# Softmax probabilities and mixed heads moved to ScalarE in a six-block, eight-core transformer kernel, with a new call order

## The edit

In both attentions the scaling by the reciprocal, one GpSimd instruction for a unit (four heads at once), becomes four ScalarE instructions, one for each head, with the head's reciprocal as the per-partition scale. The eviction of the mixed heads from PSUM goes from a VectorE copy to a ScalarE copy. The call lists of all engines and of the loads are given another order. Shown are all changed functions and three stretches of the lists; the others are permuted in the same manner.

```diff
@@ -607,10 +607,12 @@
             dve.wait_ge(self.s_p, u - 1)
         self.c.nc.vector.reciprocal(self.rinv[u % 2], self.total[u % 2]).then_inc(self.s_rinv, 1)
 
-    def pool_probs(self, pool, u):
-        pool.wait_ge(self.s_rinv, u + 1)
-        p = self.probs[u % 2]
-        self.c.nc.gpsimd.tensor_tensor(p, p, self.rinv[u % 2].unsqueeze(2).to_broadcast([P, 4, S]), ALU.mult).then_inc(self.s_p, 1)
+    def act_normed(self, act, u):
+        act.wait_ge(self.s_rinv, u + 1)
+        for i in range(4):
+            p = self.probs[u % 2][:, i, :]
+            ins = self.c.nc.scalar.activation(p, p, ACT.Copy, scale=self.rinv[u % 2][:, i:i + 1])
+        ins.then_inc(self.s_p, 1)
 
     def pe_transpose(self, pe, u):
         pe.wait_ge(self.s_p, u + 1)
@@ -643,11 +645,11 @@
                                           stop=True, skip_group_check=True)
         ins.then_inc(self.s_c, 1)
 
-    def dve_mix(self, dve, u):
-        dve.wait_ge(self.s_c, u + 1)
+    def act_mix(self, act, u):
+        act.wait_ge(self.s_c, u + 1)
         if u:
-            dve.wait_ge(self.s_o, u)
-        self.c.nc.vector.tensor_copy(self.mix, self.c.bank(self.C_BANK)).then_inc(self.s_cread, 1)
+            act.wait_ge(self.s_o, u)
+        self.c.nc.scalar.copy(self.mix, self.c.bank(self.C_BANK)).then_inc(self.s_cread, 1)
 
     def pe_project(self, pe, u):
         c, (b, n) = self.c, divmod(u, self.PARTS)
@@ -1425,10 +1427,12 @@
             dve.wait_ge(self.s_p, u)
         self.c.nc.vector.reciprocal(self.rinv, self.total).then_inc(self.s_rinv, 1)
 
-    def pool_probs(self, pool, u):
-        pool.wait_ge(self.s_rinv, u + 1)
-        p = self.probs[u % 2]
-        self.c.nc.gpsimd.tensor_tensor(p, p, self.rinv.unsqueeze(2).to_broadcast([P, REP, KEYS]), ALU.mult).then_inc(self.s_p, 1)
+    def act_normed(self, act, u):
+        act.wait_ge(self.s_rinv, u + 1)
+        for h in range(REP):
+            p = self.probs[u % 2][:, h, :]
+            ins = self.c.nc.scalar.activation(p, p, ACT.Copy, scale=self.rinv[:, h:h + 1])
+        ins.then_inc(self.s_p, 1)
 
     def pe_transpose(self, pe, u, i, ffn):
 
@@ the calls of GpSimd, the grouped-query stage @@
...
         gqa.pool_rotate(pool, 2)
-        gqa.pool_probs(pool, 0)
-        gqa.pool_probs(pool, 1)
+        gqa.pool_rotate(pool, 3)
+        ret.pool_rms(pool, 1)
+        c.norm_pow(pool, 1, 4)
         gqa.pool_rms(pool, 2)
         gqa.pool_rms(pool, 3)
-        ret.pool_rms(pool, 1)
-        gqa.pool_rotate(pool, 3)
-        c.norm_pow(pool, 1, 4)
-        gqa.pool_probs(pool, 2)
         gqa.pool_rotate(pool, 4)
         gqa.pool_keys(pool, 6)
-        gqa.pool_probs(pool, 3)
         gqa.pool_rms(pool, 4)
-        gqa.pool_rms(pool, 5)
+        moe.pool_router(pool)
         gqa.pool_rotate(pool, 5)
         gqa.pool_rotate(pool, 6)
-        moe.pool_router(pool)
-        gqa.pool_probs(pool, 4)
-        moe.pool_constants(pool)
+        gqa.pool_rms(pool, 5)
+        gqa.pool_rms(pool, 6)
         c.norm_pow(pool, 0, 5)
-        gqa.pool_rms(pool, 6)
         gqa.pool_rotate(pool, 7)
-        gqa.pool_probs(pool, 5)
         gqa.pool_rms(pool, 7)
@@ the calls of ScalarE, grouped-query units 2 to 5 @@
...
         gqa.act_exp(act, 3, 0)
         gqa.act_exp(act, 3, 1)
         gqa.act_queries(act, 4)
+        gqa.act_keys(act, 6, cross)
         gqa.act_probs(act, 2, 0)
         gqa.act_probs(act, 2, 1)
-        gqa.act_keys(act, 6, cross)
+        moe.act_weight(act, 8, cross)
         gqa.act_squares(act, 6, cross)
+        gqa.act_normed(act, 3)
+        gqa.act_mix(act, 2)
         gqa.act_queries(act, 5)
+        gqa.act_exp(act, 4, 0)
+        gqa.act_exp(act, 4, 1)
         gqa.act_probs(act, 3, 0)
         gqa.act_probs(act, 3, 1)
-        gqa.act_exp(act, 4, 0)
-        gqa.act_exp(act, 4, 1)
+        moe.act_weight(act, 9, cross)
+        gqa.act_normed(act, 4)
+        gqa.act_mix(act, 3)
+        moe.act_weight(act, 10, cross)
@@ the calls of VectorE, grouped-query units 3 to 6 @@
...
         gqa.dve_sums(dve, 5)
+        gqa.dve_reciprocal(dve, 3)
         gqa.dve_keys(dve, 6)
-        gqa.dve_mix(dve, 2)
         gqa.dve_rotate(dve, 6)
         gqa.dve_max(dve, 4)
+        gqa.dve_queries(dve, 5)
         gqa.dve_add(dve, 2)
-        gqa.dve_queries(dve, 5)
-        gqa.dve_sums(dve, 6)
-        gqa.dve_mix(dve, 3)
+        c.lo(dve, MOE + 6)
+        c.lo(dve, MOE + 7)
+        c.lo(dve, MOE + 8)
         gqa.dve_reciprocal(dve, 4)
         gqa.dve_max(dve, 5)
+        gqa.dve_sums(dve, 6)
+        c.lo(dve, MOE + 9)
         c.lo(dve, MOE + 10)
+        gqa.dve_queries(dve, 6)
         gqa.dve_add(dve, 3)
         c.norm_stats(dve, 0, 5)
-        gqa.dve_queries(dve, 6)
         c.norm_apply(dve, 0, 5)
...
```

More of the change, by code:

```diff
@@ L1747, in _ @@
+        c.load_piece(sp, FFN_IN)
+        ret.load_weights(sp)
+        c.load_piece(sp, FFN_IN + 3)
+        c.load_piece(sp, FFN_IN + 2)
+        c.load_piece(sp, FFN_IN + 1)
+        c.load_rows(sp)
+        c.load_piece(sp, GK)
+        c.load_piece(sp, WO[0])
+        c.load_piece(sp, GK_CTX)
         c.load_piece(sp, GV_CTX)
-        c.load_piece(sp, GK_CTX)
+        c.load_piece(sp, WO[3])
+        c.load_piece(sp, FFN_IN + 4)
         c.load_piece(sp, FFN_IN + 5)
-        c.load_piece(sp, GK)
@@ L1792, in _ @@
         ret.pool_distance(pool)
[L1793 to L1796, removed]
         ret.pool_zero(pool)
+        gqa.pool_keys(pool, 0)
+        c.norm_pow(pool, 0, 2)
         ret.pool_zero_values(pool, cross)
+        c.norm_pow(pool, 0, 3)
         ret.pool_vectors(pool)
[L1800 to L1803, removed]
@@ L1944, in _ @@
         ffn.pe_side(pe, 1, 0, 0, cross, ret)
+        ffn.pe_side(pe, 1, 1, 0, cross, ret)
         gqa.pe_job(pe, 3, cross, ffn)
-        ffn.pe_side(pe, 1, 1, 0, cross, ret)
         gqa.pe_x(pe, 0)
@@ L2092, in _ @@
-        ret.act_decay(act)
+        cross.act_exp(act, 1)
+        cross.act_normed(act, 0)
+        cross.act_normed(act, 1)
+        cross.act_queries(act, 3)
+        cross.act_job(act, 12)
+        cross.act_probs(act, 0)
+        cross.act_job(act, 13)
+        cross.act_exp(act, 2)
+        cross.act_mix(act, 0)
+        cross.act_probs(act, 1)
         c.hi(act, GK_CTX)
-        cross.act_exp(act, 2)
-        cross.act_probs(act, 1)
+        cross.act_queries(act, 4)
+        cross.act_exp(act, 3)
@@ L2096, in _ @@
+        c.hi(act, GV_CTX)
+        cross.act_normed(act, 2)
         cross.act_job(act, 15)
[L2097 to L2098 removed]
+        cross.act_mix(act, 1)
         c.hi(act, GK)
[L2100 removed]
+        cross.act_queries(act, 5)
         cross.act_probs(act, 2)
[L2102 to L2107 removed]
@@ L2108, in _ @@
-        cross.act_exp(act, 4)
+        cross.act_exp(act, 4)
+        cross.act_job(act, 14)
+        cross.act_normed(act, 3)
+        cross.act_mix(act, 2)
+        gqa.act_key_squares(act, 0)
+        cross.act_probs(act, 3)
+        cross.act_exp(act, 5)
+        cross.act_mix(act, 3)
+        c.hi(act, GV)
+        cross.act_normed(act, 4)
         gqa.act_weight(act, 0, cross)
-        cross.act_exp(act, 5)
         cross.act_probs(act, 4)
+        cross.act_normed(act, 5)
+        cross.act_queries(act, 6)
@@ L2124, in _ @@
+        ffn.act_linear(act, 0, 0)
         gqa.act_value(act, 1, cross)
         ffn.act_tanh(act, 0, 1)
+        cross.act_queries(act, 7)
+        ffn.act_linear(act, 0, 1)
         cross.act_exp(act, 6)
-        gqa.act_weight(act, 1, cross)
         ffn.act_round_out(act, 0)
-        gqa.act_weight(act, 2, cross)
+        cross.act_normed(act, 6)
+        gqa.act_key_squares(act, 2)
+        cross.act_mix(act, 5)
         ret.act_x(act, 0)
+        cross.act_probs(act, 6)
         cross.act_exp(act, 7)
@@ L2132, in _ @@
         ret.act_v(act, 0)
-        cross.act_probs(act, 6)
+        ret.act_decay(act)
         ret.act_qk(act, 0)
-        gqa.act_key_squares(act, 2)
+        cross.act_normed(act, 7)
+        cross.act_mix(act, 6)
+        gqa.act_weight(act, 1, cross)
         cross.act_probs(act, 7)
+        gqa.act_weight(act, 2, cross)
         gqa.act_weight(act, 3, cross)
+        cross.act_mix(act, 7)
         moe.act_weight(act, 0, cross)
+        ret.act_square(act, 0)
         moe.act_weight(act, 1, cross)
-        ret.act_square(act, 0)
@@ L2154, in _ @@
+        ffn.act_tanh(act, 1, 0)
+        gqa.act_x(act, 0)
+        moe.act_weight(act, 2, cross)
+        ffn.act_linear(act, 1, 0)
+        ffn.act_linear(act, 1, 1)
+        ffn.act_tanh(act, 1, 1)
+        gqa.act_key_squares(act, 4)
         gqa.act_squares(act, 0, cross)
-        ffn.act_tanh(act, 1, 1)
-        ffn.act_linear(act, 1, 1)
+        ffn.act_round_out(act, 1)
         gqa.act_keys(act, 4, cross)
-        ffn.act_round_out(act, 1)
-        gqa.act_value(act, 5, cross)
+        ret.act_x(act, 1)
@@ L2173, in _ @@
+        gqa.act_squares(act, 2, cross)
+        gqa.act_queries(act, 1)
+        gqa.act_exp(act, 0, 0)
+        gqa.act_exp(act, 0, 1)
```

(19 more changed lines are left out.)

488 lines of the change are left out of this document (220 added, 268 removed).

## The program it belongs to

```python
# block 2, cross attention, 16 heads of 128, 128 context keys
scores = jnp.einsum('bqhd,bkhd->bhqk', q, k)
attn = jax.nn.softmax(scores, axis=-1)
ctx = jnp.einsum('bhqk,bkhd->bqhd', attn, v).reshape(b, sq, H * HD)
return ctx @ Wo
...
# block 5, grouped-query attention, 16 heads on 4 key heads, 128 context + 128 own keys
scores = jnp.einsum('blhd,bmhd->bhlm', q, k_full) * scale + mask
probs = jax.nn.softmax(scores, axis=-1)
out = jnp.einsum('bhlm,bmhd->blhd', probs, v_full)
return out.reshape(B, L, NUM_HEADS * HEAD_DIM) @ wo
...
x = x + gated_linear_recurrence(layernorm(x))   # block 1
x = x + cross_attention(layernorm(x), ctx)      # block 2
x = x + fp8_feed_forward(layernorm(x))          # block 3
x = x + chunked_retention(layernorm(x))         # block 4
x = x + grouped_query_attention(layernorm(x), ctx)  # block 5
x = x + mixture_of_experts(layernorm(x))        # block 6, 16 experts and a shared one
```

## Baseline

| what | value |
| --- | --- |
| time, median of 3 runs | 260.85 us (260.43 to 261.53) |
| time of the profiled execution | 260.92 us |
| its span, slowest core (core 6) | 259.2 us |
| spans of the eight cores | 254.7 to 259.2 us |
| ScalarE busy | 143.8 us, 55% |
| GpSimd busy | 91.8 us, 35% |

### Profiler output for the unedited kernel

One profiled execution on the slowest core, in us unless ns is written; L12 is line 12 of the kernel. 1 busy time (PEld: TensorE's weight loads), 2 busy tenths in 40 slices (PEclk: granted clock), 3 DMA queues, 4 the chain that ended last, 5 costly groups with the idle time before them and its releaser, 6 DMA issues.

```text
span 259.2 us, 5353 instructions; the slowest of 8 cores (254.7 to 259.2 us)
## 1 busy us (share of the span) xinstructions
PE 216.5 (84%) x1960; PEld 167.1 (64%) x1960; DVE 205.8 (79%) x409; ACT 143.8 (55%) x346; POOL 91.8 (35%) x109
## 2 busy tenths in 40 slices
PE   0759997998989899894679988998889989969990
PEld 0525865887878688651358665566668777759870
DVE  2548999847789899779899988967797996674993
ACT  4677557799758682565259708653648543112410
POOL 2400072112920255305265370695345441020420
PEclk9999999999999999989599999999999999988997
DMA  5999680896840045007500420000070000000000
GB/s 121 309 329 250 207 298 1 271 293 251 268 199 0 0 151 198 4 0 233 232 3 0 130 115 4 1 0 0 3 243 3 0 4 0 0 3 4 17 6 20
DMA packets 8665, 27.02 MB, mean 104 GB/s; under 512 B 1088, under 2 KB 1856, under 8 KB 8512
## 3 DMA queue, kind: packets, MB, share of 16 engines
q1 hardware_dynamic: 8640, 26.68, 31.2%
HBM read 26.42 MB, written 0.26 MB: 103 GB/s over the span
## 4 chain that ended last, share of the span: by engine, by line
PE 38%; DVE 33%; issue 17%; POOL 5%; ACT 4%; DMA 1%; SPq 0%; DVEq 0%; ACTq 0%; POOLq 0%
PE ps L76 6%; PE ps L77 5%; PE ps L78 5%; PE ps L660 4%; PE ps L1480 4%; DVE oss_weights_then_experts L268 4%; PE ps L1464 4%; DVE x_residual L1697 3%; DVE keys_and_tables L1402 3%; POOL small L286 2%; PE ps L642 2%; PE ps L520 1%; DMA x_residual<-in_x 1%; ACT oss_keys_values_then_gqa L1417 1%; PE ps L966 1%
## 5 line engine op out<-in xcount | busy, mean ns | idle before, releaser
L76 PE MATMUL ps<-xT_parts,oss_weights_then_experts 128*128 128x128 f16 x184 | 33.1, 224 | 1.5 <-DVE work L493 1.5
L77 PE MATMUL ps<-xT_parts,oss_weights_then_experts 128*128 128x128 f16 x184 | 33.0, 224 | 0.0
L78 PE MATMUL ps<-xT_parts,oss_weights_then_experts 128*128 128x128 f16 x184 | 33.0, 224 | 0.0
L268 DVE SCALAR_TENSOR_TENSOR oss_weights_then_experts<-staging_ring,oss_weights_then_experts 128x768 f16<-128x768 f32 (+1 forms) x23 | 29.1, 1287 | 3.2 <-ACT oss_weights_then_experts L257 3.2
L286 POOL TENSOR_TENSOR small<-small,neghalf 128x1 f32<-128x1 f32 x12 | 7.4, 616 | 56.2 <-DVE small L281 56.2
L257 ACT ACTIVATE oss_weights_then_experts<-staging_ring 128x768 f16<-128x768 f32 (+1 forms) x23 | 20.3, 916 | 8.4 <-PE ps L660 4.6
L613 POOL TENSOR_TENSOR work<-work,small 128x512 f32<-128x512 f32 x8 | 9.9, 1244 | 36.4 <-DVE small L608 36.4
L1431 POOL TENSOR_TENSOR oss_keys_values_then_gqa<-oss_keys_values_then_gqa,keys_and_tables 128x1024 f32<-128x1024 f32 x8 | 15.8, 1973 | 19.8 <-DVE keys_and_tables L1426 19.8
L76 PEld LDWEIGHTS ps<-xT_parts,oss_weights_then_experts 128*128 128x128 f16 x184 | 18.5, 100 | 2.6 <-DVE work L493 2.3
L1417 ACT ACTIVATE oss_keys_values_then_gqa<-ps,keys_and_tables 128x256 f32<-128x256 f32 x32 | 17.7, 568 | 2.9 <-DVE keys_and_tables L1406 2.8
L1662 POOL TENSOR_TENSOR retention_then_experts<-gqa_weights,retention_then_experts 128x512 f16<-128x512 f32 (+1 forms) x10 | 10.1, 1014 | 25.7 <-ACT retention_then_experts L1656 25.5
(11 more groups left out here) (258 smaller groups left out, 701.2 us busy)
## 6 DMA issues: line engine op xcount, KB each, us to landing
staging_ring<-in_piece SPq DMA_DIRECT2D x22, 512.0 KB, 7.9
staging_ring<-in_piece SPq DMA_DIRECT2D x17, 384.0 KB, 5.5
gqa_weights<-in_piece SPq DMA_DIRECT2D x8, 512.0 KB, 8.2
oss_weights_then_experts<-in_piece SPq DMA_DIRECT2D x4, 512.0 KB, 9.8
gqa_weights<-in_ret_weights SPq DMA_DIRECT2D x1, 1024.0 KB, 15.0
x_residual<-in_x SPq DMA_DIRECT2D x2, 128.0 KB, 3.0
ctxT_raw<-in_piece SPq DMA_DIRECT2D x1, 256.0 KB, 6.3
out<-x_residual SPq DMA_DIRECT2D x2, 128.0 KB, 1.7
```

The costliest lines, as they stand in the source:

```text
L76: nc.tensor.matmul(out, a[0], b[0], start=start, stop=False, skip_group_check=True)
L77: nc.tensor.matmul(out, a[0], b[1], start=False, stop=False, skip_group_check=True)
L78: return nc.tensor.matmul(out, a[1], b[0], start=False, stop=stop, skip_group_check=True)
L268: self.nc.vector.scalar_tensor_tensor(out=self.parts[i][1], in0=self.slot(i), scalar=WS if i != CTX else 1.0, in1=self.parts[i][0], op0=AL ...
```

## Measured

The edit saved 4.8% of the run time.

The kernel after took 248.5 us (median of four runs, 246.95 to 249.34) against 260.65 us of the kernel before on the same chip (260.43 to 261.53). The ratio is 0.9521 [0.9469, 0.9573]: 4.8% faster, 12.1 us. The prediction named the side (faster) and not the size: 258.3 us, with 252 as the low end. The profiled execution took 248.38 us with a span of 246.3 us on core 7; the eight cores span 242.6 to 246.3 us, against 254.7 to 259.2 before. Comparisons leave disturbed runs out; where too few were left for an interval, the text says "no interval".

The account below looks back on a forecast made before the run. The prediction held that no engine bounds the whole kernel (TensorE busy 216.5 of 259.2 us, VectorE 205.8). Gains of 3.7 and perhaps 1 us, less about 2 us for ScalarE's crowding, net some 2.5 us: 258.3 us, range 252 to 265.

Parts of the forecast that it names:

- The matmuls are untouched, so the gain comes from gaps of TensorE: Whole kernel: matmuls not touched, so gain can only come from TensorE gaps that VectorE or GpSimd cause; TensorE busy 216.5 us.
- ScalarE takes on 24 us of scalings and 11 us of copies: ScalarE, both attentions: 64 scalings estimated at 24 us, sixteen copies at 11 us; busy time 143.8 to about 178 us.
- ScalarE's crowding gives back 2 us: ScalarE, tight by stage, notably 180 to 200 us and 40 to 60 us: its crowding gives back about 2 us.
- 19 were forecast: ScalarE from 180 to 200 us: 13.79 us busy plus two units' scalings and copies, 19 of 20 us.
- VectorE's backlog is worth a third of its 11 us of copies, 3.7 us: VectorE: sixteen copies leave, 11.0 us; a third of that, as its chain share says, gives 3.7 us.
- The latency of a unit hardly changes: Path of an attention unit: four scalings of about 0.45 us replace one of 1.97, a copy replaces a copy.
- The norms wait 1 us less for GpSimd: Norms: shorter waits for GpSimd give perhaps 1 us.
- The new order has to level the load: From 40 to 60 us, ScalarE already at 16.42 us: the new order moves weight conversions about, which has to level this.
- The range, 252 to 265 us: Whole kernel: range around the predicted 258.3 us; chance of faster 0.54, no change 0.14, slower 0.32.
- two small gains and one small loss: Whole kernel: VectorE's backlog 3.7 us and norm waits 1 us gained, ScalarE's crowding 2 us lost; net some 2.5 us.

## Looking back

### Why the prediction was right in its side and wrong in its size

**The main cause.** VectorE is relieved, in two ways, in an order of calls that lets ScalarE take the work: GpSimd's scalings no longer hold up VectorE's instructions, and VectorE no longer copies the mixed heads. In the new order, as shares of the time before, the old engines take 1.008 (264.2 us), the copies alone on ScalarE 0.981, the scalings alone on ScalarE 0.957 (251.1 us) and both 0.952. So the two moves together are worth 14.6 us and the order by itself loses 2.2 us (shares of 260.65 us). The scalings are the larger part: 13.5 us moved first, 7.5 us moved second. TensorE's idle time that ended with a VectorE instruction fell from 28.0 us a core with the old engines in the new order to 20.7 us in the kernel after.

How the scalings cost time was tried on the kernel after, where they are worth 7.5 us. There the largest part that was isolated is contention: a GpSimd multiplication of the scaling's size that reads SBUF and that nobody waits for costs 3.2 us more than fills of about the same duration (254.23 against 251.04 us), and it stretches VectorE's 128x2 operation from 205 to 414 ns and a 128x768 conversion from 952 to 1800 ns. GpSimd's plain occupation by the fills costs 1.7 us (not told apart from none). 2.6 us are left after subtraction and were not isolated. In the traces TensorE waits 1.2 us a core for the GpSimd scaling itself (in one of them the scaling began 2.0 us after its reciprocal and TensorE waited 0.91 us); the rest stays open.

The Trainium skill, "SBUF — State Buffer", section "Who interferes with whom", says that a VectorE instruction with two SBUF inputs contends with a GpSimd instruction that reads SBUF, and not with one that only writes it. The traces agree: the 128x2 operation has a mean of 414 ns with the reading multiplications and of 205 ns with the fills.

**"The matmuls are untouched, so the gain comes from gaps of TensorE": right.** TensorE was busy 216.5 us before and 215.7 us after, its idle time fell from 34.9 to 25.5 us a core, and the span fell from 259.2 to 246.3 us. In the chain that ended last its share rose from 38% to 57% while VectorE's fell from 33% to 17%.

**"ScalarE takes on 24 us of scalings and 11 us of copies": right.** It took 23.9 and 9.5 us. Its busy time rose from 143.8 to 173.4 us against 178 forecast.

**"ScalarE's crowding gives back 2 us": wrong for the kernel as written, right for half of it.** With the new engines in the old order the kernel took 265.7 us, 1.2% over the kernel before, and TensorE waited 12.7 us a core for ScalarE in place of 2.1 us; the crowding is real where ScalarE's list isn't rewritten. In the new order TensorE waits 2.9 us for it: from 180 to 200 us ScalarE is busy 16.79 us of 20, where 19 were forecast, and TensorE all of the 20 us.

**"VectorE's backlog is worth a third of its 11 us of copies, 3.7 us": this is the step that failed.** Relief of VectorE was the right kind of gain, but the term counted only the instructions that leave VectorE, and nothing for those that stay. These get shorter when GpSimd's scalings go: VectorE's busy time fell by 20.1 us, only 11 us of it copies. With the copies put back on VectorE in the kernel after, its busy time is still 11.6 us below the kernel before, and the kernel takes 251.1 us. The evidence was in the trace of before: the 128x2 operation has a mean of 374 ns and took 0.16 us where GpSimd ran nothing long, and a conversion took 2.29 us beside a GpSimd scaling. Summed over the kernel before, VectorE's instructions were 17.7 us longer than their own short durations, and after 6.9 us. The copies themselves are worth about 7 us while GpSimd scales and about 1 us when it does not (ratios of 0.9565 and 0.9521, whose intervals overlap); that 3.7 us lies between the two is chance.

**"The latency of a unit hardly changes": right for the instruction, wrong for the wait around it, and it is not where the gain is.** In the grouped-query attention four scalings of 509 ns replace one instruction of 1973 ns. In the cross attention four of 413 ns replace one of 1244 ns. From the end of the reciprocal to the scaled probabilities a unit took 1.4 us (cross) and 2.6 us (grouped-query) before, and 3.2 and 3.4 us after, with the wait in the engine's line: the probabilities come later in the faster kernel.

**"The norms wait 1 us less for GpSimd": wrong, and small.** VectorE's norm application waited 4.8 us for GpSimd before and 4.6 us after.

**"The new order has to level the load", without a price: too little.** The order alone, with the old engines, took 264.2 us against 262.3 us, so it looks worthless by itself. Yet the new engines gain only with it, and it holds one gain of its own. In the feed-forward of the second sequence the kernel before converts weights and rotates queries ahead of the gating, TensorE is busy 6.22 of 12 us there (116 to 128 us) and its granted clock falls to 0.78. Reordering just that stretch, with the load of one piece moved behind that of a piece needed earlier, made the old kernel 1.4% faster (0.986 [0.9829, 0.9891], 3.6 us). In the kernel with the whole new order and the old engines the gain is lost ahead of that stretch: TensorE comes to it at 112.4 us in place of 104.8 us. A difference of 2.6 us also stands between two executions whose lists are equal up to there (104.8 and 107.4 us), so the 7.6 us is not all the order's; what makes the rest was not isolated.

**The range, 252 to 265 us.** Its low end stood 9 us under the kernel before. The sum had two small gains and one small loss (3.7, 1 and 2 us, which make 2.7 and were written as 2.5) and no term for contention, so the low end allowed for errors of size and not for a missing mechanism. The side was right, by the right engine; the size was not, since what the scalings did to VectorE was missing from it.

### What to carry to other kernels

When work moves off GpSimd, don't price only what leaves GpSimd; look at the durations of VectorE's instructions, those with two SBUF operands above all. A mean well above the shortest one of the same shape (374 against 160 ns here) can be time that VectorE stands beside GpSimd's reads, and here it came back when the reading operation went to ScalarE. Two moves that relieve the same engine don't add up: price each with the other done and undone. Where each engine carries out a fixed list, a move between engines and the order of the lists, loads included, are one change: here order alone took 1.008 of the time before, engines alone 1.012, both 0.952, and a list with one load in the wrong place lost 9.4 us in one wait.

### What the runs showed of the hardware that was not expected

A tiny operation pays the whole price: in the kernel before, a VectorE operation on 128x2 elements (0.16 us at its shortest) took 1.20 us, until the 1.90 us GpSimd multiplication that it ran beside had ended. What it paid followed from the GpSimd instruction's end and not from its own length.

The faster kernel holds the largest such case of all. Its timeline at 40 us (start, duration, engine, line; VectorE first, then GpSimd):

```profile
40.55 6.47 DVE L264 TENSOR_SCALAR ffn_weights<-staging_ring 128x1024 fp8e4<-128x1024 f32 x2
...
40.69 4.04 POOL L907 TENSOR_TENSOR retention_then_experts<-retention_then_experts,rows 128x2048 f32<-128x2048 f32 x1 [8.74 <-DMA rows<-in_rows]
44.67 1.80 POOL L855 MEMSET retention_then_experts<- 128x2048 f16 x1
```

Its waits from 40 to 60 us:

```profile
PE ps L76 <- DVE work L493: 4.7, 1, 4.7
```

Two roundings of weights to fp8 with one SBUF operand, of about 0.66 us each when free, took 6.47 us together, 5.87 us of it the second: it ended at 47.02 us, 0.55 us after GpSimd's multiplication and the fill behind it (46.47 us). TensorE waited 4.7 us for what stood behind them, and its granted clock is 0.83 in this window. On seven of the eight cores the rounding ended 0.55 us after the fill. On core 6 it ended 0.55 us after the multiplication, and there the fill took 2.35 us in place of 1.80. So a fill and such a rounding held each other up here, in either order, while fills added where the scalings had been left the two-operand instructions at their short durations (205 and 952 ns). These are readings of the traces; no kernel was run to try it.

The Trainium skill, "SBUF — State Buffer", section "Who interferes with whom", says that tensor_scalar can enter modes that hold the port pair shared with GpSimd and that the one that comes second blocks for the other's whole instruction. The traces agree: 5.87 us for the rounding where the fill went first, 2.35 us for the fill where the rounding did.

The ScalarE copy with a scale for each partition costs 413 ns for 128 columns and 509 ns for 256, so a call of 256 columns is far cheaper by the element. One GpSimd multiplication took 1.04 us for 512 columns and 1.90 us for 1024, at its shorter durations.
